# Block-by-block waits for the first expert's gathered features, and another PSUM bank for the last expert's routing matrix

### What is the reference?

```python
logits = jnp.einsum('bsd,ed->bse', hidden_states, gate_w)
scores = jax.nn.softmax(logits, axis=-1).transpose(0, 2, 1)
topk_w, topk_idx = jax.lax.top_k(scores, cap)
x_tok = jnp.take_along_axis(hidden_states[:, None, :, :], topk_idx[..., None], axis=2)
g = jnp.einsum('becd,efd->becf', x_tok, Wg)
u = jnp.einsum('becd,efd->becf', x_tok, Wu)
h = jax.nn.gelu(g, approximate=False) * u
eo = jnp.einsum('becf,edf->becd', h, Wd) * topk_w[..., None]
...
flat = flat.at[flat_idx].add(eo.reshape(-1, d))
...
shared = jnp.einsum('bsf,df->bsd', jax.nn.gelu(gs, approximate=False) * us, Ws_d)
return out + shared
```

### Which lines change?

The first expert's gate product (item 1) waits, ahead of each of its four feature blocks, for the copies of that block, instead of for all copies ahead of the first. The last expert's routing matrix goes through bank 5, not 4. TensorE no longer waits for `give_last` right behind its transposes: it waits for the four writes of `give` ahead of the down product of item 2, and for `give_last` behind the gate product of item 4.

```diff
@@ VectorE
             dve.wait_ge(give_ps, 3)
-            dve.tensor_scalar(give_last[:].rearrange("p t c -> p (t c)"), bank(4), last_weight[:, E - 1:E], None,
+            dve.tensor_scalar(give_last[:].rearrange("p t c -> p (t c)"), bank(5), last_weight[:, E - 1:E], None,
                               ALU.mult).then_inc(give_done, 1)
@@ TensorE
-            def item_up(n, weights, shared_parts, off, in_, done):
+            def item_up(n, weights, shared_parts, off, in_, done, each=None):
...
                     for dt in range(KT):
+                        if each:
+                            each(dt)
                         for fh in range(2):
                             ins = pe.matmul(ps[64 * fh:64 * (fh + 1), dst, :], x_slot[:, e, dt, :],
...
-            pe.wait_ge(slot_done[0], 2 * KT - len(BY_DVE))
-            pe.wait_ge(slot_done[1], len(BY_DVE))
-            item_gate(1)
+            def copied(dt):
+                g = KT + dt
+                by_dve = sum(d <= g for d in BY_DVE)
+                pe.wait_ge(slot_done[0], g + 1 - by_dve)
+                if by_dve:
+                    pe.wait_ge(slot_done[1], by_dve)
+
+            item_up(1, w_g, None, 0, wg_in, g_ps, copied)
             item_transpose(0)
...
             pe.wait_ge(last_T_done, NT)
             pe.wait_ge(give_done, 2)
             for t in range(NT):
-                ins = pe.transpose(ps[:, 4, P * t:P * (t + 1)], give_last_T[:, t].rearrange("p h s -> p (h s)"), ident[:])
+                ins = pe.transpose(ps[:, 5, P * t:P * (t + 1)], give_last_T[:, t].rearrange("p h s -> p (h s)"), ident[:])
             ins.then_inc(give_ps, 1)
-            pe.wait_ge(give_done, 5)
             for n in range(3, LAST - 1):
                 if n > 3:
                     item_gate(n)
+                if n == 4:
+                    pe.wait_ge(give_done, 5)
                 item_transpose(n - 1)
                 item_value(n)
+                if n == 3:
+                    pe.wait_ge(give_done, 4)
                 item_down(n - 1)
```

### What did one profiled run look like?

One profiled execution on the slowest core, in us unless ns is written; L12 is line 12 of the kernel. 1 busy time (PEld: TensorE's weight loads), 2 busy tenths in 40 slices (PEclk: granted clock), 3 DMA queues, 4 the chain that ended last, 5 costly groups with the idle time before them and its releaser, 6 DMA issues.

```text
span 661.9 us, 10401 instructions
## 1 busy us (share of the span) xinstructions
PE 636.7 (96%) x4216; PEld 413.3 (62%) x4216; DVE 312.5 (47%) x643; ACT 255.4 (39%) x488; POOL 34.8 (5%) x38
## 2 busy tenths in 40 slices
PE   6989999999999999999998998999999999999997
PEld 5758777777778787678887664444444444343433
DVE  4965636354454516655778785423223222323123
ACT  5645536354545535546776252111121212211110
POOL 0300000000000000636000000000000000000000
PEclk9999999999999999999999999999999999999999
DMA  8211010101150000030319644989999999999972
GB/s 297 101 63 65 2 64 1 65 11 54 71 249 0 2 1 1 2 112 0 132 36 429 248 179 179 374 357 399 394 417 414 406 400 402 393 377 388 375 295 72
DMA packets 14347, 129.55 MB, mean 196 GB/s; under 512 B 2720, under 2 KB 2848, under 8 KB 6240
## 3 DMA queue, kind: packets, MB, share of 16 engines
q1 hardware_dynamic: 12576, 127.15, 49.1%
q10 hardware_dynamic: 1728, 1.77, 0.8%
HBM read 125.90 MB, written 1.05 MB: 192 GB/s over the span
## 4 chain that ended last, share of the span: by engine, by line
PE 78%; DVE 8%; DMA 5%; ACT 5%; ACTq 2%; issue 2%; SPq 1%; DVEq 0%
PE ps L1214 23%; PE ps L1501 14%; PE ps L1538 7%; PE ps L1511 5%; PE ps L1408 5%; DMA w_u<-in_wu 4%; PE ps L1284 4%; PE ps L1357 3%; PE ps L1551 3%; PE ps L1260 3%; PE ps L1295 2%; PE ps L1325 2%; PE ps L1455 2%; ACTq L396 2%; PE ps L1467 1%
## 5 line engine op out<-in xcount | busy, mean ns | idle before, releaser
L1538 PE MATMUL ps<-w_d,hid_T 128*64 128x512 f32 x256 | 58.2, 596 | 1.0 <-issue 0.7
L1501 PE MATMUL ps<-w_u,x_slot 128*64 128x512 f32 x256 | 58.1, 595 | 1.0 <-DMA w_u<-in_wu 1.0
L1501 PE MATMUL ps<-w_g,x_slot 128*64 128x512 f32 x256 | 58.1, 595 | 0.8 <-ACT x_slot L779 0.8
L582 ACT ACTIVATE probs<-ps,neg_max 128x512 f32<-128x512 f32 x64 | 43.5, 687 | 39.1 <-DVE neg_max L898 39.1
L741 ACT ACTIVATE hid<-ps 128x512 f32<-128x512 f32 x24 | 14.4, 598 | 102.6 <-PE ps L1501 76.8
L1214 PE MATMUL ps<-wv_hi,ctx_hi 128*128 128x512 f32 x128 | 51.6, 403 | 0.5 <-ACT v_s L563 0.5
L878 DVE COPY probs_T<-ps 128x512 f32<-128x512 f32 x28 | 19.4, 692 | 64.8 <-PE ps L1284 64.8
L1214 PE MATMUL ps<-wv_lo,ctx_hi 128*128 128x512 f32 x128 | 49.9, 390 | 0.0
L1214 PE MATMUL ps<-wv_hi,ctx_lo 128*128 128x512 f32 x128 | 49.9, 390 | 0.0
L898 DVE TENSOR_REDUCE neg_max<-ps 128x1 f32<-128x512 f32 x64 | 39.7, 682 | 18.4 <-PE ps L1260 18.3
L1076 DVE TENSOR_TENSOR hid<-hid,ps 128x512 f32<-128x512 f32 x24 | 16.5, 687 | 65.2 <-PE ps L1501 35.6
(11 more groups left out here) (246 smaller groups left out, 1183.0 us busy)
## 6 DMA issues: line engine op xcount, KB each, us to landing
w_u<-in_wu SPq DMA_DIRECT2D x16, 2048.0 KB, 15.7
w_d<-in_wd SPq DMA_DIRECT2D x16, 2048.0 KB, 12.0
w_g<-in_wg SPq DMA_DIRECT2D x16, 2048.0 KB, 13.2
ctx_raw<-in_ctx SPq DMA_DIRECT2D x7, 1024.0 KB, 4.8
w_qkv<-in_wqkv SPq DMA_DIRECT2D x1, 3072.0 KB, 15.2
ws_g<-in_wsg SPq DMA_DIRECT2D x1, 2048.0 KB, 7.8
ws_u<-in_wsu SPq DMA_DIRECT2D x1, 2048.0 KB, 7.9
ws_d<-in_wsd SPq DMA_DIRECT2D x1, 2048.0 KB, 21.3
```

Source lines behind the costliest of these rows:

```text
L582: act.activation(probs[:, p, :], bank(SCORE[p]), ACT.Exp, bias=neg_max[:, p:p + 1], scale=1.0, accum_out=row_sum[:, p:p + 1]).then_inc(exp ...
L1501: ins = pe.matmul(ps[64 * fh:64 * (fh + 1), dst, :], x_slot[:, e, dt, :], weights[e % 2][:, dt, BANK * fh:BANK * (fh + 1)], start=(dt == 0 ...
L1538: ins = pe.matmul(ps[64 * fh:64 * (fh + 1), 6 + side(n), :], hid_T[:, side(n), j, 64 * fh:64 * (fh + 1)], w_d[e % 2][:, KT * fh + j, :], s ...
```

### How long did it take before?

| | |
|---|---|
| median of 3 runs | 666.02 us (664.43 to 666.73) |
| the profiled execution's own time | 663.74 us |
| its span in the profile | 661.9 us |
| TensorE (PE) busy | 636.7 us, 96% |
| VectorE (DVE) busy | 312.5 us, 47% |
| ScalarE (ACT) busy | 255.4 us, 39% |
| weight and data loads (queue q1) | 127.15 MB, 49.1% of the time of 16 DMA engines |
| granted TensorE clock | 1.00 in every stretch looked at from 404 us on |

### What happened to the run time?

Change in run time: -0.32%.

| | before | changed |
|---|---|---|
| median, 11 runs each | 664.43 us | 662.88 us |
| ratio to before | | 0.9968 (95% interval 0.9956 to 0.9981) |
| median of a second session, 23 and 12 runs | 665.16 us | 663.47 us |
| ratio to before, second session | | 0.9979 (0.9966 to 0.9992) |
| span of the profiled execution | 661.9 us | 661.0 us |

The kernel is faster by 1.55 and 1.69 us by the medians, which is 0.23% and 0.25%. The ratios are estimates of their own from the fast runs and not quotients of these medians: they stand for 0.32% and 0.21%, each give or take about 0.13%. One of the first eleven runs of the kernel before, of 813.78 us, was a slow one and does not count in the ratio.

What follows compares the result with a forecast made beforehand. The prediction took TensorE, almost without a pause in the expert stage, as the bound, with weight loads following the buffers it frees. Its terms, 0.83 + 0.85 - 0.1 = 1.6 us, gave 664.4 us (0.24% less), range 662.8 to 666.2.

Steps and rivals of the forecast that it cites:

- The first wait goes, 0.83 us: TensorE's idle between the last gather product and the first expert's gate product, waiting for all eight copies; 0.83 us taken off.
- The second wait goes, 0.85 us: Transpose of item 2 waiting for give_last; with the routing matrix in bank 5 the wait goes, 0.85 us taken off.
- Less 0.1 for the new waits between matmuls: First expert's gate product: the waits per feature block cost perhaps 0.1 us of the 0.83 us gained.
- The moved waits ask for things that end one to three microseconds before TensorE comes to them: Moved waits for give_done: what they ask for ends one to three microseconds before TensorE comes to them.
- Sum 1.6 us: Total gain on TensorE in the expert stage: 0.83 + 0.85 - 0.1 = 1.6 us.
- Within 0.3% is the likeliest, 0.67: Verdict on the whole kernel: 0.24% less predicted; chances faster 0.27, same 0.67, slower 0.06.
- The loads move with TensorE, so the gain lasts to the end: Weight loads wait for buffers TensorE frees; the load issued at 439.47 and all behind it move 1.6 us earlier.
- The loads could end later and cost 2.5 us: Strongest opposing case: loads overlap small stores of expert rows, finish later; TensorE waits 2.5 us longer, for 666.9 us.

### Why was the prediction right in its mechanism and wrong in its verdict?

The main cause of the measured outcome: TensorE no longer waits at two places, for the last copy of the gathered features ahead of the first expert's gate product and for the scaled routing matrix ahead of the transpose of item 2. It starts both sooner, and by that reaches the release of expert 3's w_d buffer 1.97 us sooner (32.83 us after the gather's end, not 34.80, in two profiled executions of each kernel). The device time fell by 1.55 us in one session and by 1.69 in another (medians), with ratios 0.9968 (0.9956 to 0.9981) and 0.9979 (0.9966 to 0.9992).

*"The first wait goes, 0.83 us."* Right in kind. With the waits per feature block alone the kernel took 664.29 us to 665.12 of before (0.9977), and the distance from the gather to the load fell by 0.87 us. The last feature block was never waited for: VectorE's last copy ended at 406.52, and the product that began at 405.72 took 3.65 us and comes to that block in its last quarter. In the kernel before, the mark of idle time names ScalarE, but its last copy had ended at 404.80 and VectorE's at 405.39, so it was VectorE's copy that TensorE waited for, as predicted.

*"The second wait goes, 0.85 us."* Right in kind. With the other bank alone the kernel took 664.78 us (0.9993, interval 0.9978 to 1.0008), which the times can't tell from nothing; in its trace the wait is gone and the distance 1.05 us shorter.

*"Less 0.1 for the new waits between matmuls."* Wrong. From the start of the first expert's gate product to that of its value product it was 3.45 us before and 3.48 after: 0.03 us.

*"The moved waits ask for things that end one to three microseconds before TensorE comes to them."* They cost nothing, as said, but the room was larger: 5.4 us for `give` (ended 429.53, asked for at 434.93) and about 9 for `give_last`.

*"Sum 1.6 us."* This is the step that failed, as a size: the terms were read from the marks of idle time, and TensorE gained 1.97 us up to the release of the buffer. The mark counts from the end of the last record, and that end lies behind the point where the next operation can start: the four transposes are recorded with 0.60 us, but the work behind them starts 0.44 us after they do when nothing holds it. Counted from start to start the two waits were worth 1.12 - 0.22 = 0.90 and 1.45 - 0.44 = 1.01 us. The Trainium skill, "TensorE: Matmul & The Clock Gate", sections "Single matmul latency" and "Back-to-back issue gap", keeps the latency of one matmul apart from the smaller distance of two in a stream. This trace agrees, with 0.60 and 0.44 us.

*"Within 0.3% is the likeliest, 0.67."* Missed: the first session has 0.32%, clear of no change, and the second 0.21%, inside. The forecast 1.6 us is 0.24% of 666.02 us, and 1.97 us is 0.30%, on the line itself. So the terms that were too small put the sum too far inside, and on which side of the line a session then falls is scatter: the intervals reach 0.13% to either side, more than the whole difference of 0.37 us between the two sums, and by the medians both sessions lie at the forecast size (0.23% and 0.25%). Whether 1.6 or 1.97 us reached the end the times can't tell. With a sum so near the line, 0.67 for one side of it was too much, even had the terms been right. That the measured 662.88 us lies just inside the range, which began at 662.8, says little: the forecast 664.4 was worked from a median of three runs of 666.02, and over 11 runs the kernel before has 664.43.

*"The loads move with TensorE, so the gain lasts to the end."* Right for the load itself, which was issued 1.97 us sooner after the gather. Behind it no loss is seen: from the load to the last value product it took 202.15 and 203.47 us in two executions of the kernel before, 202.05 and 203.43 in two of the changed one; that none was lost is shown only within the 1.4 us by which executions of one kernel differ. The reason given, that the queue had been drained by then, holds for a short time only: in the kernel before the DMA engines were busy at a share of 1.09 from 437 to 438 us and of 0.33 and 0.12 in the two microseconds behind, so about 1.5 us of that place lay idle, of which about 0.5 is left after the change (estimates from these shares, and 0.47 from 438 to 439 us after). Where in the kernel a gain is made matters. When 4.6 us of TensorE's work were taken away behind 475 us instead, where the loads queue without a break, the kernel took 664.34 us, not less than the changed kernel's 663.47: TensorE waited 4.8 us for a load that had been issued 2.46 us earlier and came 0.67 us later, and the clock, which fell during that wait, took 2.1 us more.

*"The loads could end later and cost 2.5 us."* It did not happen. The last value product waited 0.54 us for its load after and 0.65 before, and 1.12 in a second execution of each.

What is not settled: how much further an early gain would pass. With 3.7 us of TensorE's work left out just ahead of that load the kernel took 660.24 us, 3.2 less than the changed one by the medians of few runs, but the traces show only 1.1 to 2.4 us of it at the last value product.

### What carries over to other kernels?

Size a wait from the start of the work ahead of it to the start of the work behind it, and take off the distance that these two have when nothing holds them; the mark of idle time is too small, here by 0.07 and 0.16 us. Where two limits lie close together (here TensorE and the weight loads), ask at which point of the queue a gain is made: ahead of a place where the DMA engines still ran dry no loss of 1.97 us was seen, behind it nothing of 4.6 us arrived. When a sum comes within its own uncertainty of a threshold, say so in the chances.

### What did the runs show of the hardware?

TensorE's granted clock fell to half (1.2 GHz) inside the gather in some profiled executions, and in others of the same kernel it stayed at 2.4 GHz. The mean clock of the runs says that this is common: 10 of 12 runs of the kernel before and 8 of 12 of the changed one are at 0.997 or less. TensorE had idled shortly ahead of it in both cases, for 1.30 us in the changed kernel, where the clock fell, and for 1.29 in the kernel before, where it did not; no run here shows what decides. A gather product is recorded with 0.41 us instead of 0.29 there.

The clock also fell around longer waits for a load: behind 2.51 us of waiting the value product took 5.35 us, and behind 4.78 us 5.77, for 3.65 at 2.4 GHz. Behind waits of 1.12 us it took 3.65. So such a wait cost up to 2.1 us more than its own length. The Trainium skill, "TensorE: Matmul & The Clock Gate", section "HAM oscillation — how this bites in real kernels", describes this course: a wait for a DMA, and the products behind it at half clock. The trace agrees, with a granted clock of 0.50 from 604 to 610 us in the kernel with 4.6 us less work.

Loads issued into a full queue did not land sooner for being issued sooner: the same 2 MB load took 24.11 us from issue to landing in one execution and 27.24 us when it was issued 2.46 us earlier, with the DMA engines' share at 1.01 from 500 to 600 us in both.
